# Attention with routed experts on one core: expert update sums made inside the first sixteen heads, key rows on VectorE, a shorter lead into the heads

### What is the reference?

```python
x = L0_attn_x                       # (8, 512, 512) f32
xn = _layernorm(x)
# attention: 8 query heads, 2 key heads, DH = 64, rope, causal
scores = einsum('bhtd,bhsd->bhts', q, k) * scale
out = softmax(where(causal, scores, NEG)) @ v
qp, kp = q[..., :3] . dirs, k[..., :3] . dirs          # per head
geo_out = softmax(where(causal, qp[..., :, None] * kp[..., None, :], NEG)) @ v
s = (out + head_scales * (geo_out - out)) @ Wo
# experts: E = 8, TOP_K = 2, A = 64 atoms, NS = 4096 places of the 512 x 512 W
logits = clip(xn @ gate_w.T); top_w, top_idx = top_k(logits, 2); rw = softmax(top_w)
deltas = softmax(expert_atom_weights) @ atoms          # (8, 4096)
weighted = deltas * sigmoid(importance)
rows, cols = mask_idx // 512, mask_idx % 512
vals = einsum('tk,tks->ts', rw, weighted[top_idx])
contrib = segment_sum((xn[:, cols] * vals).T, rows)    # places can repeat
g = silu(xn @ W.T + contrib.T)
return x + s * g
```

### What does the change do?

The lead loses the large equality compare, the three-part product, the sums, counts and places; each is made for four of the 32 columns at a time: every even step 0 to 14 makes the parts on VectorE, the odd step behind it sums them on TensorE and takes them on VectorE. The two key rows of 512 keys that this needs are broadcast from DRAM two units ahead. The small products for deltas and importance come after the projections of batch 0. The steps start at g = -3, with batch 1's tiles at g = -2 to 1. The 16 spreads start at step 16 in place of 0, the scatters at step 32 in place of 17, from step 48 two in a step. The key rows KG (`one_head_rows`) are made by VectorE in place of GpSimd. The first loads are reordered. At the far end the gather of `pair_d` is issued in step 60, `list_rows` stands in step 61 in place of 62, the first two expert tiles' rows are transposed in step 63, and the split of expert 0's weights (and 1's on VectorE) stands ahead of the last head's values.

```diff
-FIRST = -6
+FIRST = -3
+UPS = 8
 def tile_at(g, r):
     for i in range(NI):
+        if g == r + NI - 1 + i:
+            return NI + i
         n = batch_at(g, r + 2 * i)
-        if n is not None:
+        if n is not None and n > 1:
...
+    if 1 <= g < 2 * UPS and g % 2 == 1:
+        uses += [("up", g // 2)]
+    if g == -2:
+        uses += [("w", k) for k in range(NC)]
...
-        FIRST_SCATTER = SPREADS + 1
+        FIRST_SPREAD = 2 * UPS
+        FIRST_SCATTER = FIRST_SPREAD + SPREADS
+        def scatters_at(g):
+            k, single = g - FIRST_SCATTER, 2 * (NG - H - FIRST_SCATTER) - NSC
+            if k < 0 or g >= NG - H:
+                return ()
+            return (k,) if k < single else (2 * k - single, 2 * k - single + 1)
# SyncE
+            def load_keys(u):
+                sp.dma_start(KEYR[u % 2], key_d[u * NI * P:(u + 1) * NI * P].rearrange("(a s) -> a s", a=1)
+                             .broadcast_to((P, NI * P))).then_inc(keys_in[u % 2], 16)
-            sp.wait_ge(keys_out, 16)
-            sp.dma_start(idx_row, key_d.rearrange("(a s) -> a s", a=1).broadcast_to((P, NS))).then_inc(keys_in, 16)
# GpSimd
-                if 0 <= g < NG - 2:
-                    one_head_rows(g + 2)
+                for c in scatters_at(g):
+                    scatter(c)
+                if g == NG - 4:
+                    gather_pairs()
# TensorE
+            def update_sums(u):
+                name = ("up", u)
+                pe.wait_ge(block_made, 2 * (u + 1))
+                work_wait(pe, work_free, name)
+                dst = wbank(name)
+                for j in range(NI):
+                    for a in range(3):
+                        pe.matmul(dst[:, j * E * J4:(j + 1) * E * J4], EQ[:, j * P:(j + 1) * P], UPG[:, j, a, :],
+                                  start=a == 0, stop=a == 2)
+                for j in range(NI):
+                    last = pe.matmul(dst[:, NI * E * J4 + j:NI * E * J4 + j + 1], EQB[:, j * P:(j + 1) * P],
+                                     ones_row[:, 0:1], start=True, stop=True)
+                last.then_inc(wsem(name, work_full), 1)
 def step(g):                       # TensorE
+                if 1 <= g < 2 * UPS and g % 2 == 1:
+                    update_sums(g // 2)
+                if g == -2:
+                    weight_columns()
-                if g == NG - 2:
+                if g == NG - 3:
                     list_rows()
+                if g == NG - 1:
+                    pe.wait_ge(lists_made, LISTS)
+                    rows_in(0)
+                    rows_in(1)
# ScalarE
 def step(g):
+                if g == NG - 1:
+                    act.wait_ge(dp_in, 16 * NC)
+                    leading_weights(0)
# VectorE
+            def one_head_rows(g):
...
+                dve.tensor_scalar(KG[g % 3][0:24, :], KRX[n % 2][0:24, :], onehot[0:24, h:h + 1], None, ALU.mult) \
+                    .then_inc(kg_made, 1)
 def heads_step(g):
-                if g == NG - 1:
+                if g == NG - 2:
                     take_lists()
...
+                if 0 <= g < NG - 2:
+                    one_head_rows(g + 2)
...
+                if 1 <= g < 2 * UPS and g % 2 == 1:
+                    take_sums(g // 2)
...
+                if g == FIRST:
+                    update_values()
+                if g == FIRST + 1:
+                    update_parts()
+                if 0 <= g < 2 * UPS and g % 2 == 0:
+                    equal_keys(g // 2)
+            def equal_keys(u):
+                at_ = slice(u * NI, (u + 1) * NI)
+                eq = EQ.rearrange("p (n s) -> p n s", n=NI)
+                dve.wait_ge(keys_in[u % 2], 16 * (u // 2 + 1))
+                dve.tensor_tensor(eq, KEYR[u % 2].rearrange("p (n s) -> p n s", n=NI),
+                                  keyc[:, at_].unsqueeze(2).broadcast_to((P, NI, P)), op=ALU.is_equal).then_inc(equal_made, 1)
+                dve.tensor_tensor(UPG.rearrange("p n a (e j) -> p n (a e) j", j=J4),
...
+                dve.tensor_tensor(EQB.rearrange("p (n s) -> p n s", n=NI), eq,
+                                  before[:].unsqueeze(1).broadcast_to((P, NI, P)), op=ALU.mult).then_inc(block_made, 1)
+            low_weights(0)
+            low_columns(0)
+            low_columns(1)
+            low_weights(1)
+            take_values(NG - 1)
+            dve.wait_ge(ao_made, NG)
```

More of the change, by code:

```diff
@@ L300, in build @@
         K2 = sb("K2", [P, KVH, T], F32R)
+        maskN = sb("maskN", [P, P], BF16)
+        onehot = sb("onehot", [P, H])
+        hs = sb("hs", [P, 3, H])
+        mhalf = sb("mhalf", [P, 1])
+        V = sb("V", [P, 3, NI, KVH, DH])
+        NMG = sb("NMG", [P, 2, NI, H])
         NM = sb("NM", [P, 2, NI])
@@ L390, in build @@
         keys_out = sem("keys_out")
-        keys_in = sem("keys_in")
+        keys_in = [sem(f"keys_in{k}") for k in range(2)]
+        wkv_in = sem("wkv_in")
+        xns_out = [sem(f"xns_out{k}") for k in range(2)]
+        equal_made = sem("equal_made")
+        block_made = sem("block_made")
+        sum_taken = sem("sum_taken")
+        up_made = sem("up_made")
+        hs_made = sem("hs_made")
         spread_made = sem("spread_made")
@@ L496, in traffic @@
                 sp.wait_ge(xn_made, t + 1)
-                sp.dma_start(xn_d[row:row + P, :], XN[t % 2][:]).then_inc(xn_out[t % 2], 16)
-                if 6 <= t + 2 < NT:
+                stored = xns_out[t - 2] if t in (2, 3) else xn_out[t % 2]
+                sp.dma_start(xn_d[row:row + P, :], xn_tile(t)).then_inc(stored, 16)
+                if t < 2:
+                    load_x(t + 6)
+                if 6 <= t < NT - 2:
                     load_x(t + 2)
@@ L520, in _ @@
                     heads_out(g // H, 0)
-                if 0 <= g < SPREADS:
-                    c, r = g // NC, g % NC
-                    sp.wait_ge(spread_made, g + 1)
+                if 0 <= g < 2 * UPS - 4 and g % 2 == 0:
+                    sp.wait_ge(equal_made, g // 2 + 1)
+                    load_keys(g // 2 + 2)
+                if FIRST_SPREAD <= g < FIRST_SPREAD + SPREADS:
+                    c, r = (g - FIRST_SPREAD) // NC, (g - FIRST_SPREAD) % NC
+                    sp.wait_ge(spread_made, g - FIRST_SPREAD + 1)
                     sp.dma_start(upd_d[c * P * NB:(c + 1) * P * NB, :].rearrange("(p b) w -> p b w", p=P)
@@ L887, in route_counts, with weight_columns @@
                 last.then_inc(wsem(name, work_full), 1)
+            def update_sums(u):
[11 more added lines that the diff above has]
+                last.then_inc(wsem(name, work_full), 1)
+            def weight_columns():
+                pe.wait_ge(late_in, 16)
+                for k in range(NC):
+                    work_wait(pe, work_free, ("w", k))
+                    for r in range(NC):
+                        last = tr(wbank(("w", k))[:, r * P:(r + 1) * P], WF[:, r, k * P:(k + 1) * P])
+                    last.then_inc(wsem(("w", k), work_full), 1)
             def list_rows():
@@ L895, in list_rows, with rows_in @@
                 tr(work[0][:, 128:128 + NJ], PL[:, :, 1], NJ).then_inc(pl_rows, 1)
+            def rows_in(j):
+                k, t = j % 4, j - NJ
+                rows = XG[k] if t < 0 else head_rows(t)
+                if t < 0:
+                    pe.wait_ge(xg_in[k], 16 * (j // 4 + 1))
+                else:
+                    pe.wait_ge(fa_in[head_slot(t)], 16 if t < 4 else 16 * ((t - 4) // AHEAD + 1))
+                if j >= 4:
+                    pe.wait_ge(xgt_made, j - 3)
+                for c in range(NC):
+                    last = tr(TB[k][:, c * P:(c + 1) * P], rows[:, c * P:(c + 1) * P])
+                last.then_inc(xg_read, 1)
             def step(g):
@@ L962, in _ @@
             transpose_x(0)
+            pe.wait_ge(pre["dve"], DVE_WXQ)
+            project_q(0)
             transpose_x(1)
             pe.wait_ge(pre["dve"], DVE_WEIGHTS)
-            pe.wait_ge(pre["act"], ACT_AWT)
[L966 to L971, removed]
+            project_rest(0)
+            project_q(1)
+            transpose_x(2)
+            project_rest(1)
@@ L973, in _ @@
+            project_q(2)
+            transpose_x(3)
+            project_rest(2)
+            project_q(3)
+            project_rest(3)
+            pe.wait_ge(consts_in, 16 * 6)
+            pe.wait_ge(pre["act"], ACT_AWT)
             for n in range(NSC):
-                last = pe.transpose(SG[0][:, n * E:(n + 1) * E], imp_sb[:, n * P:(n + 1) * P], ident[A:A + E, A:A + E])
+                last = pe.transpose(CB[0][:, n * E:(n + 1) * E], imp_sb[:, n * P:(n + 1) * P], ident[A:A + E, A:A + E])
@@ L998, in _ @@
-            last.then_inc(pre["pe"], 1)
-            pe.wait_ge(late_in, 16)
-            for k in range(NC):
-                work_wait(pe, work_free, ("w", k))
-                for r in range(NC):
-                    last = tr(wbank(("w", k))[:, r * P:(r + 1) * P], WF[:, r, k * P:(k + 1) * P])
-                last.then_inc(wsem(("w", k), work_full), 1)
```

(88 more changed lines are left out.)

268 lines of the change are left out of this document (104 added, 164 removed).

### What does the profiler show before the change?

The page is one execution under the profiler, slowest core; times in us unless marked ns, Lnnn a source line. Parts: engine busy times, 40 slices in busy tenths (PEclk is TensorE's granted clock), DMA queues, the critical chain, the costliest instruction groups (busy, mean ns, idle before and its releaser), DMA issues.

```text
span 1092.3 us, 19565 instructions
## 1 busy us (share of the span) xinstructions
PE 992.1 (91%) x6584; PEld 839.8 (77%) x6584; DVE 735.9 (67%) x1689; ACT 603.4 (55%) x1732; POOL 460.5 (42%) x411
## 2 busy tenths in 40 slices
PE   2867999999989989989999989878999999999997
PEld 2856777877878878878878878767888888877785
DVE  3694777777777777777777676748444544446777
ACT  2134887887776776776776778755111211113332
POOL 3051254244365465465475352434232223207664
PEclk9788999999999999999999999878999999999999
DMA  9101222232211211211210104347554545449997
GB/s 274 65 1 59 77 98 74 101 98 78 60 42 22 61 41 23 61 41 23 61 41 13 31 20 169 92 160 243 171 161 159 160 157 163 157 141 321 400 401 268
DMA packets 66462, 130.72 MB, mean 120 GB/s; under 512 B 14174, under 2 KB 23582, under 8 KB 65656
## 3 DMA queue, kind: packets, MB, share of 16 engines
q1 hardware_dynamic: 48608, 93.41, 24.4%
q0 software_dynamic: 17760, 36.07, 11.9%
HBM read 76.40 MB, written 53.04 MB: 119 GB/s over the span
## 4 chain that ended last, share of the span: by engine, by line
PE 50%; DVE 17%; ACT 14%; DMA 10%; issue 5%; POOL 2%; SPq 0%; DVEq 0%; POOLq 0%; ACTq 0%
DMA out<-FO 6%; PE O L869 5%; ACT PT L1146 5%; PE sg L1057 5%; PE sg L1058 4%; PE sg L1056 4%; PE work L716 4%; DVE NM L1416 4%; PE work L733 3%; PE cb L716 3%; PE work L735 3%; PE work L734 3%; ACT GT L1157 3%; PE sg L803 3%; DVE PT L1435 2%
## 5 line engine op out<-in xcount | busy, mean ns | idle before, releaser
L622 POOL TENSOR_SCALAR KG<-KRX,onehot 24x512 fp32r<-24x512 f32 x64 | 100.2, 1565 | 291.0 <-DVE PT L1435 290.9
L1146 ACT ACTIVATE PT<-sg,NM 128x512 f32<-128x512 f32 (+3 forms) x256 | 135.3, 538 | 133.0 <-DVE NM L1416 133.0
L869 PE MATMUL O<-V,CTS 128*128 128x64 f32 x1280 | 173.5, 277 | 0.0
L869 PEld LDWEIGHTS O<-V,CTS 128*128 128x128 f32 x1280 | 165.5, 198 | 2.5
L697 POOL DMA_INDIRECT XG<-xn_d,TLI x71 | 73.4, 1034 | 167.5 <-PE work L716 84.3
L1416 DVE TENSOR_REDUCE NM<-sg 128x1 f32<-128x512 f32 (+3 forms) x256 | 116.2, 475 | 35.7 <-PE sg L819 20.5
L1157 ACT ACTIVATE GT<-sg,NMG 128x512 f32<-128x512 f32 (+3 forms) x256 | 135.3, 540 | 2.9 <-PE sg L819 2.3
L1435 DVE SCALAR_TENSOR_TENSOR PT<-GT,RR,PT 128x512 f32<-128x512 f32 (+3 forms) x256 | 134.2, 545 | 2.3
L803 PE MATMUL sg<-K,QT 128*128 128x512 f32 (+3 forms) x256 | 101.6, 397 | 9.4 <-ACT PT L1146 7.4
L1165 ACT ACTIVATE CTS<-cb 128x384 f32<-128x384 f32 (+1 forms) x192 | 103.6, 540 | 8.8 <-PE cb L716 8.6
L716 PE MATMUL cb<-ident,PT 128*128 128x128 f32 x640 | 107.1, 283 | 0.0
(11 more groups left out here) (245 smaller groups left out, 2398.0 us busy)
## 6 DMA issues: line engine op xcount, KB each, us to landing
y_d<-YG SPq DMA_DIRECT2D x71, 256.0 KB, 2.0
xn_d<-XN SPq DMA_DIRECT2D x32, 256.0 KB, 3.1
upd_d<-DP SPq DMA_DIRECT2D x16, 512.0 KB, 2.7
DP<-upd_d SPq DMA_DIRECT2D x4, 2048.0 KB, 11.2
FX<-in_L_attn_x SPq DMA_DIRECT2D x32, 256.0 KB, 8.5
out<-FO SPq DMA_DIRECT2D x32, 256.0 KB, 7.6
X<-in_L_attn_x SPq DMA_DIRECT2D x28, 256.0 KB, 3.0
ao_d<-DP SPq DMA_DIRECT2D x14, 512.0 KB, 3.7
```

Source lines behind the costliest of these rows:

```text
L869: last = pe.matmul(O[:, i, :], CTS[:, g % 2, o:o + P], V[:, n % 3, j, h // REP, :], start=j == 0, stop=j == i)
L1146: act.activation(PT[g % 2][:, OFF[i]:OFF[i] + w], SG[bank][:, at_:at_ + w], ACT.Exp, bias=NM[:, g % 2, i:i + 1], accum_out=LS[:, g % 2, 0, ...
```

### How fast was the old version?

| what | value |
| --- | --- |
| time, median of 3 | 1097.9 us |
| the profiled execution: time, span | 1094.03 us, 1092.3 us |
| PE, DVE, ACT, POOL busy | 91%, 67%, 55%, 42% of the span |
| mean granted TensorE clock | 0.970 |
| busy tenths of PE, first three of 40 slices | 2, 8, 6 |
| busy tenths of PE, slices of the heads | 8 or 9 |
| the heads begin, the last head ends | about 117 us, about 732 us |

### What did the forecast say?

It took the heads as bounded by TensorE (busy 569.5 of 615 us) and the lead by no single engine. 1098 - 29 + 18 - 2 = 1085 us, 8 times in 10 between 1068 and 1101 us.

### Did it help?

Run time went up by 0.58%.

The changed kernel takes 1103.24 us, the median of 8 runs (1098.76 to 1109.63), against 1098.86 us before (8 runs, 1094.51 to 1102.93). The ratio is 1.0058 with a 95% interval of 1.0035 to 1.0082: slower by about half a per cent. The profiled execution took 1102.77 us, its span is 1101.0 us, 8.7 us over the 1092.3 us of before. That is twice the 4.4 us between the medians: the profiled execution of before, with 1094.03 us, was quicker than any of those eight (1094.51 us the quickest).

What follows compares the result with a forecast made beforehand.

Steps and rivals of the forecast that it cites:

- The lead: Ahead of the heads, 85 us from 32 to 117: bounded by no single engine, to get 29 us shorter, an estimate.
- Taking the blocks, sums and places out of the lead: Ahead of the heads: VectorE's large blocks, equality compare, copies and places leave the chain, 15 us less in all.
- Three steps fewer: End of the lead: half of the steps g = -6 to -1, which took 33 us, go, 14 us less.
- The heads: Most of the work removed from the lead comes back here, on TensorE and VectorE: 18 us more in all.
- one more tile's projection: TensorE in the heads: added work of some 5 us, of which its idle time can hide little.
- The update work itself: In the heads: 128 small matmuls on TensorE, some 9 us, and about 20 us of VectorE blocks in sixteen heads.
- The key rows on VectorE: All 64 heads: rows of 1.56 us on GpSimd take perhaps a third of that on VectorE.
- The strongest way to slower: VectorE work delays row maxima, 0.5 us per head; earlier lists wait costs 8 us: 1113 us; over 1% slower, chance 0.09.
- The far end: After the heads: TensorE waits longer for the lists, but the first expert's rows and weights are ready; 2 us gain.

### Why was the prediction wrong?

The changed kernel came out slower by 0.6% (1103.24 against 1098.86 us), where 1085 us was forecast, faster by 1.2%, with a range of 1068 to 1101 us. Sorted by stretches of the two profiled executions, the difference is -24.0 (the lead) + 25.3 (heads 0 to 15) - 1.5 (heads 16 to 51) + 6.8 (heads 52 to 54) + 2.1 (from head 55 to the end) = +8.7 us, of which the medians show 4.4. The main cause: the 24.0 us that the shorter lead saves are given back in heads 0 to 15 (25.3 us), where the tiles of the next batch now stand in four steps running beside VectorE's new blocks. With six lead steps in place of three, heads 0 to 15 took 16.8 us less for a start 7.8 us later. The squeezed scatters and the early wait for the lists then put the time above that of before.

**The lead, forecast 29 us shorter: right in kind, 5 us too much.** Head 0's step starts at 85.8 us in place of 109.8, so 24.0. Taking the blocks, sums and places out of the lead was forecast at 15 us and gave 16.2 (with all six lead steps kept, head 0 starts at 93.6 us). Three steps fewer were forecast at 14 us and gave 7.8.

**The heads, forecast 18 us longer: the step that failed.** It priced the moved work by its busy time and spread it over the heads. The heads up to 54 grew by 25.3 - 1.5 + 6.8 = 30.6 us. Three things stood behind that:

- The forecast added "one more tile's projection, some 5 us", to TensorE. But the shorter lead puts four tiles of batch 1 into steps running (g = -2 to 1, their rotations on VectorE in steps 0 to 3), where they stood in every second step, and the update work lands in the same steps. Steps 0 to 7 hold a tile and a half more of projection (44 in place of 32 matmuls with the high part of the weights on the high part of the tile, eight to a tile) and two more rotations. TensorE's idle time in heads 0 to 7 rose from 6.9 to 13.9 us and its granted clock fell from 1.00 to 0.93. With the six lead steps alone put back, head 0 started 7.8 us later and those eight heads took 84.6 us in place of 101.9; the kernel took 1090.9 us, 12.3 less than the changed one. Of that its trace has 9.0 us by head 16, and 5.3 in heads 52 to 54, where nothing was edited and less time stood at half clock. The three steps cut from the lead are a net loss. The Trainium skill says in "TensorE: Matmul & The Clock Gate", section "HAM oscillation — how this bites in real kernels", that waits inside a stream of matmuls can send the clock back to half, so that a gap is paid a second time. By that rule the wait costs more than its own length, and the trace agrees in kind: the changed kernel spends 13.6 us at half clock in heads 0 to 7, the kernel before and the one with six lead steps none.
- The update work itself, forecast at "some 9 us" for TensorE and "about 20 us of blocks" for VectorE, is paid for the larger part on VectorE: without any of it heads 0 to 15 took 171.5 us against 187.7, and with only VectorE's blocks cut to one unit of eight 177.9. VectorE was the less busy engine by the share of the whole stretch, 75% against 93%, and still its blocks stand directly ahead of the row maxima that release the next scores: in heads 8 to 15 ScalarE waited 24.8 us for row maxima, 19.6 without the update work and 12.5 before the change. The blocks are 13.2 us busy, TensorE's 128 matmuls 5.6 us. What the last 6.4 us are paid on, between the sums on TensorE and their taking on VectorE, stays open. The two costs also meet: heads 0 to 15 took 162.4 us before, 171.5 with the short lead but without the updates (9.1 more), 170.9 with the updates but with six lead steps (8.5 more), and 187.7 with both, 25.3 more and so 7.7 us over the sum of the two. The Trainium skill, in "VectorE: DVE Perf Modes", section "The TRN2 errata — SBUF-src ops pay a fixed extra latency per instruction", gives (N+151)/0.96 ns for an addition of two float32 tensors of N elements, 691 ns measured at 512. The trace has nearly the same for another operation of that size: the 512-column compare of int32 keys took 690 ns.
- The forecast said nothing of the scatters, which now start at step 32 and must end in step 55. Eight steps running got two of them. Each takes 1.6 us on GpSimd and the next waits up to 3.9 us more for it to land, so the queue runs behind, and the split of batch 7's last tile with it: 3.3 us of waiting for TensorE in step 53 (1.2 before) and 13.6 us at half clock around it (3.4 before), 6.8 us in all. With the pairs moved behind the last split of each batch, heads 52 to 54 took 25.2 us in place of 32.6 and the kernel 1091.2 us. In kernels that kept the pairs, two with the same wait of 3.3 us and 3.4 us at half clock took 29.4 us for these heads. So some 3 us of the 6.8 are the half clock of that execution; whether the wait calls it up is not shown.

**The key rows on VectorE, feared at 0.5 us per head: not seen.** Heads 16 to 51, which have them and no update work, took 359.5 us against 361.0, and heads 8 to 15 without the update work took 80.4 against 81.4, though ScalarE's waits for row maxima were longer there (19.6 us in place of 12.5). A row takes 0.47 us on VectorE and took 1.56 us on GpSimd, and it sits behind the last mix of the head. The strongest way to slower that the forecast named was more VectorE work that delays the row maxima in all 64 heads, and an early wait for the lists, priced at 8 us. The first half did not come from the key rows; it did come from the blocks, in the first sixteen heads alone. The second half came: with the lists one step later the kernel was 6.7 us faster. The price named for the two together was also added up wrongly: 1098 - 29 + 50 is 1119 us, even without the 8, and not 1113.

**The far end, forecast 2 us shorter: wrong in sign.** Step 61 took 16.4 us in place of 7.5. TensorE asks for the gathered lists a step earlier, and they land only 1.1 us sooner in step 61; its wait grew from 4.2 to 9.3 us, and its clock stood at half for 23.9 us from within that wait on, where before it was 13.7 us. The readier rows and weights gave some of that back: expert 0 starts 9.5 us after the last step's start in place of 15.5. With the lists alone put one step later the kernel took 1096.6 us, 6.7 less. So the readier rows are not worth the early wait as the gather stands. In the kernel with VectorE's blocks for one unit only, where the lists stood as early, the gather was issued ahead of the last load of the experts' weights, landed after 6.6 us in place of 10.0, and TensorE waited 0.4 us; from the start of step 61 to expert 0 it was 24.7 us, the shortest of all kernels (35.5 in the changed one, 32.6 before). No run changed that order alone.

With the six lead steps, the later lists and the moved pairs of scatters together, and the update work and key rows left as the change has them, the kernel took 1080.3 us, 1.5% faster than before (ratio 0.9851, 0.9821 to 0.9880). Its head 0 starts 16.0 us sooner than before the change and its heads 0 to 15 take 8.5 us longer. So the main idea, the update table made in the heads, gains 7.5 us by head 16 when the lead keeps its six steps; together with the three schedules around it, it lost. What stays open is why the kernel with the scatters alone moved fell by 12 us where its heads 52 to 54 account for 7.

### What carries over to other kernels?

When a lead is shortened by starting the steady steps sooner, look at what the first steady steps then hold: work that stood in every second step and now stands in each, plus anything new, cost more here than its busy time, since TensorE waited more and also ran at half clock for a while. Price moved work by what it stands ahead of on its engine, and not by that engine's busy share alone, and ask of every deadline that moves (here the scatters' first step) what must now be squeezed between it and the fixed end. A wait for a DMA does not get cheaper by being asked for earlier; put its consumer where the data has landed, and look at which transfer is issued just ahead of it. And compare a single profiled execution with the median before adding up its stretches: here 8.7 us stood for 4.4.

### What did the hardware show that was not expected?

- A 24 x 512 product by a scalar per partition took 1.56 us on GpSimd and 0.47 us on VectorE.
- Pairs of 128-row accumulating scatters, 128 bytes a row, the second waiting for the first to land, were issued 3.8 to 5.5 us apart (5.5 for those at 639.68 and 645.19 us): 1.6 us of GpSimd's own time and 2.2 to 3.9 us of waiting.
- The gather of the lists took 9.2 to 10.8 us from issue to landing in the six kernels where the last load of the experts' weights was issued 0.5 to 3.5 us ahead of it, longest where the two stood closest, and 6.6 and 7.0 us in the two where the load was issued 3.3 us behind it. That the load is the cause was not tried alone.
- The cost of TensorE waits is not the wait alone: in steps 52 to 54 a wait that was 2.1 us longer than before went with a stretch 6.8 us longer, with 13.6 us at half clock in place of 3.4. Steps 53 and 54 took 20.2 us in place of 23.4 in the kernel without update work, where the wait was the same 3.3 us and the low clock shorter.
